# Scan states written as contiguous runs, with a ScalarE copy into batch order for the row product

## The chip, the cores and the metric

The kernel runs on one core of a Trainium2 chip. The metric is the device time of one execution in microseconds, the median of several. TensorE is PE below (its weight loads PEld), VectorE is DVE, ScalarE is ACT, GpSimd is POOL and SyncE, which issues the DMAs, is SP.

## The reference, cut to what matters

A decoder layer on x of shape (32, 256, 256) (batch, time, width): attention, then a recurrent mixer over the 256 time steps, then a quantized dense layer, each with its own layernorm and residual. The change is in the recurrence. Its inputs of all steps are worked out ahead, since only `state` is carried through nonlinear work:

```python
def step(carry, xs):
    r, state = carry
    qt, kt, vt = xs
    r = decay * r + kt * vt
    retained = (qt * r).reshape(B, D)
    inp = retained @ Wi.T + bi
    gate = jax.nn.sigmoid(inp @ Wg.T + bg)
    blended = gate * state + (1.0 - gate) * inp
    state = jnp.tanh(blended @ A.T + inp @ Bm.T)
    out = state @ Wo.T + bo
    return ((r, state), out)
```

So x + out (with its row normalized afterwards) needs, per step and in order, the product gate * state, a product with A, and a tanh. `out` hangs on nothing that a later step needs.

## The kernel before

There are three stages, one after the other on every engine. The first goes over the 32 batches and does attention, the gates and, for all steps, the part of the tanh's argument that does not depend on the state (`drive`). The second is the scan over time, 256 steps in groups of 16 (`step16`), and the third is the quantized layer.

In the scan, width lies on the 128 partitions in two halves k, and the 32 batches are columns. The steps of one `step16` have the number q from 0 to 15. One step is this ring:

- DVE (`step16` of the vector block) waits for the last state and multiplies it with the gates: `uh`, both halves in one instruction, rounded to 16 bits (L1072); `u`, the same product in float32, one instruction per half (L1074); and `ul` = `u` - `uh`, one per half (L1077). Then, in the time left, it does one of four pieces of row work for an older chunk (`row_work`, L1045 to L1057): residual add, bn_stats with bn_aggr, normalize, absolute maximum.
- PE does 12 matmuls with `uh` and 8 with `ul` (L681, 128x32 each) against parts of A, on top of the drive that lies in the PSUM bank already. Ahead of them, while DVE works, it does a quarter of an older chunk's product with Wo, two float32 matmuls (`rows_quarter`, L650), and at q%4 = 2 also two transposes of drive rows for the next four steps (`turn_drive`, L660).
- ACT takes the tanh from PSUM into the state (L737; every ACT copy goes through the helper at this line). After q%4 = 1 it also copies the gates of four coming steps into `gnow`, the tile `attn` (shown as attn<-gate).

The states of 16 steps lie in `state`, which is the tile `xres`, of shape [128, 2, 2, 256]: q//8, half k, then 256 columns. A chunk c is four steps of equal parity within eight, 4 steps x 32 batches = 128 rows of output. The row product uses a chunk's 128 columns as weights, so their order is the order of the output's partitions, and residual load and output store are written for the order (batch, step). That is why `state_of(q)` puts a step's 32 batches four elements, or 16 bytes, apart:

```python
return state[:, q // 8, :, P * (q % 2):P * (q % 2 + 1)]\
    .rearrange("p k (b t) -> p k b t", t=4)[:, :, :, q % 8 // 2]
```

The order of work on each engine is written out by hand, with semaphores between engines. PE waits for `state_ready` before the first quarter of a chunk; chunk c is multiplied in the four steps from q = 4(c+2) on. `xhat` is a tile of the first stage, not used in the scan.

Of the kernel before, what the change touches and what calls it, by code (L numbers as in the profile page):

```python
# [14 lines left out]
P = 128  # L15
B = 32
S = 256
# [3 lines left out]
KD = D // P  # L21
# [60 lines left out]
def wait(eng, sem, value):  # L82

    if isinstance(value, int) and value <= 0:
        return
    eng.wait_ge(sem, value)
# [28 lines left out]
def bass_decoder_layer(nc, x, ctx_in, wq, bq, wk, bk, wv, bv, wo, bo, Wi, bi, Wg, bg, A, Bm, Wo, bo2, decay,  # L115
                       w8, wscale, bias, row_masks, out):
    with ExitStack() as st:
        def sb(name, shape, dt=F32):
            return st.enter_context(nc.sbuf_tensor(name, shape, dt))
# [4 lines left out]
        def sem(name):  # L124
# [39 lines left out]
        xhat = sb("xhat", [P, KD, D])  # L164
# [35 lines left out]
        scol = sb("scol", [P, KD])  # L200
        dblk, xblk = cin[:, :, 0, :], xin[:, :, :, :].rearrange("p i k d -> p (i k) d")
        state = xres
        gnow = attn[:, :, :].rearrange("p k (t b) -> p k t b", b=B)

        turned_y = [cin[:, 0], cin[:, 1], attn[:, :, :], attnT[:, :, :]]
# [5 lines left out]
        mbank, sbank, pvbank, tbank = bank[0:2], bank[2:4], bank[4][:, 0:S], bank[5]  # L211
# [7 lines left out]
            max_scores max_taken max_row scores_ready probs_ready pv_ready pv_copied sums_inv heads_ready  # L219
            attnT_ready bias_added x2_ready x2_biased x2_stored ln2_stats ln2_moments ln2_eps ln2_rstd xn2_ready  # L220
            csq_ready r_ready gated inp_ready th_ready gate_ready mixed drive_ready drive_stored kv_copied w8_cast
            a_scaled a_parts state_zero gates_ready drive_turned u_high u_full u_low step_summed state_ready rows_ready
            x3_ready ln3_stats ln3_moments ln3_eps ln3_rstd xn3_ready amax_ready
            own_max max_spread all_max scale_ready scale_inv scol_ready
            ff_rounded ff_turned ff_copied ff_summed ff_first ff_second ff_back out_ready
# [3 lines left out]
        V = lambda n: sems[n]  # L229
# [36 lines left out]

        def state_of(q):

            return state[:, q // 8, :, P * (q % 2):P * (q % 2 + 1)]\
                .rearrange("p k (b t) -> p k b t", t=4)[:, :, :, q % 8 // 2]  # L270

        def rows8(n, i):

# [85 lines left out]
        def _(sp):  # L359
# [6 lines left out]
            def load_weights():  # L366

                load(wq_sb[:, :, :], wq.rearrange("(k p) n -> p k n", p=P))
                for k in range(KD):
                    load(bq_c[:, k:k + 1], bq[k * P:(k + 1) * P].rearrange("(p a) -> p a", a=1))  # L370
                load(masks[:, :], row_masks)
                for (dst, _, _), src in zip(turned, (Wi, Wg, A, Bm, Wo)):
                    load_later(dst, src.rearrange("(k p) n -> p k n", p=P))
                for dst, src in ((wo_sb, wo), (w8_raw, w8)):
                    load_later(dst[:, :, :], src.rearrange("(k p) n -> p k n", p=P))
                for dst, src in ((bi_c, bi), (bg_c, bg), (bias_c, bias), (ws_c, wscale.rearrange("n a -> (n a)"))):
                    for k in range(KD):
                        load_later(dst[:, k:k + 1], src[k * P:(k + 1) * P].rearrange("(p a) -> p a", a=1))
                for k in range(KD):
                    load_later(decay_c[:, k:k + 1], decay[0, H // KD * k:H // KD * (k + 1), :]  # L380
                               .rearrange("h (a b) -> h a b", a=1).broadcast_to((H // KD, HD, 1)))
                for dst, src in ((bo_row, bo), (bo2_row, bo2)):
                    load_later(dst[:, :], src.rearrange("(a n) -> a n", a=1).broadcast_to((P, D)))
# [84 lines left out]
        def _(pe):  # L468
# [174 lines left out]
            def rows_quarter(n, c, part):  # L643

                half, k = part // 2, part % 2
                if part == 0:

                    pe.wait_ge(V("state_ready"), n * 16 + (8 * (c // 2) + 7 + c % 2))
                    wait(pe, V("x3_ready"), n * 4 + (c - 1))
                ins = pe.matmul(sbank[c % 2][:, half * P:(half + 1) * P], state[:, c % 4 // 2, k, c % 2 * P:(c % 2 + 1) * P],  # L650
                                WoT[:, k, half * P:(half + 1) * P], start=(k == 0), stop=(k == KD - 1))
                if part == 3:
                    ins.then_inc(V("rows_ready"), 1)
# [10 lines left out]
            def step16(n, last=False):  # L664
                for q in range(16):
                    i, q4 = q // 4, q % 4
                    acc = mbank[i % 2][:, 0:KD * P].rearrange("p (m t b) -> p m t b", m=KD, b=B)[:, :, q4, :]
                    if q4 == 2 and not (last and i == 3):
                        turn_drive(n, i + 1)

                    if not (isinstance(n, int) and 4 * n + i < 2):
                        rows_quarter(n, i - 2, q4)

                    pe.wait_ge(V("u_high"), n * 16 + (q + 1))
                    for rhs, ws in ((uh, 3), (ul, 2)):
                        for k in range(KD):
                            if rhs is ul:
                                pe.wait_ge(V("u_low"), n * 32 + (2 * q + k + 1))
                            for w in range(ws):
                                for m in range(KD):  # L680
                                    ins = pe.matmul(acc[:, m], Apart[:, w, k, m * P:(m + 1) * P], rhs[:, q % 2, k, :],  # L681
                                                    start=False, stop=(rhs is ul and k == KD - 1 and w == ws - 1),
                                                    skip_group_check=True)
                    ins.then_inc(V("step_summed"), 1)
# [4 lines left out]
            for c in (-2, -1):  # L689
                for part in range(4):  # L690
                    rows_quarter(S // 16, c, part)
# [43 lines left out]
        def _(act):  # L735
            def copy(dst, src, signal, func=ACT.Copy, **kw):
                act.activation(dst, src, func, **kw).then_inc(V(signal), 1)  # L737
# [108 lines left out]
            def gates(n, i):  # L846

                wait(act, V("u_full"), n * 32 + (8 * i - 8))
                at = 4 * (i % 2)
                copy(gnow[:, :, at:at + 4, :], gate[:, :, bass.ds(n * 16 + 4 * i, 4), :], "gates_ready")  # L850

            def step16(n, last=False):
                for q in range(16):
                    i, q4 = q // 4, q % 4

                    act.wait_ge(V("step_summed"), n * 16 + (q + 1))
                    copy(state_of(q),
                         mbank[i % 2][:, 0:KD * P].rearrange("p (m t b) -> p m t b", m=KD, b=B)[:, :, q4, :],
                         "state_ready", ACT.Tanh)
                    if q4 == 1 and i < 3:  # L860
                        gates(n, i + 1)
                    if q4 == 1 and i == 3 and not last:
                        gates(n + 1, 0)

            gates(0, 0)
            for n in range(S // 16):
                step16(n, last=(n == S // 16 - 1))


            act.wait_ge(V("scol_ready"), 1)  # L870

# [15 lines left out]
        def _(dve):  # L887
# [143 lines left out]
            dve.wait_ge(V("x2_stored"), 16 * B)  # L1031
            dve.wait_ge(V("pv_ready"), 4 * B)
            dve.memset(state_of(15), 0.0).then_inc(V("state_zero"), 1)
            dve.wait_ge(V("state_zero"), 1)

# [24 lines left out]
            def step16(n):  # L1060
                for q in range(16):
                    i, j = q // 4, q % 2
                    last = state_of((q - 1) % 16)

                    summed, *halves = (v if isinstance(n, int) else dve.compute_val(v)
                                       for v in (n * 16 + q, n * 32 + (2 * q + 1), n * 32 + (2 * q + 2)))

                    if isinstance(n, int) and n == 0 and q == 0:
                        dve.wait_ge(V("gates_ready"), 1)
                    g = gnow[:, :, q % 8, :]  # L1070
                    wait(dve, V("state_ready"), summed)
                    dve.tensor_tensor(uh[:, j], g, last, ALU.mult).then_inc(V("u_high"), 1)  # L1072
                    for k in range(KD):
                        dve.tensor_tensor(u[:, j, k], g[:, k], last[:, k], ALU.mult).then_inc(V("u_full"), 1)  # L1074
                    for k in range(KD):
                        dve.wait_ge(V("u_full"), halves[k])
                        dve.tensor_tensor(ul[:, j, k], u[:, j, k], uh[:, j, k], ALU.subtract).then_inc(V("u_low"), 1)  # L1077
                    lag, piece = ((3, 0), (3, 1), (4, 3), (3, 2))[q % 4]
                    if not (isinstance(n, int) and 4 * n + i < lag):
                        row_work(n, i - lag, piece)  # L1080
# [68 lines left out]
```

## Time and profile before

| | |
|---|---|
| median of 3 runs | 1354.29 us (1353.31 to 1354.75) |
| the profiled execution | 1354.15 us |
| its span, first to last instruction | 1352.3 us |
| granted clock of PE, mean over the span | 0.909 |
| PE busy | 1222.0 us (90%) |
| DVE busy | 1008.3 us (75%) |
| ACT busy | 630.7 us (47%) |
| POOL busy | 341.8 us (25%) |

A granted clock of 1 is 2.4 GHz and of 0.5 is 1.2 GHz. Busy time counts what an engine's instructions cover; the ends of matmuls are modelled. The lines name the source line, the engine, the output and input tiles and the shapes.

### The profile page before, as it was taken

What the parts mean: (1) busy time and instruction counts of PE and PEld (TensorE: products, weight loads), DVE (VectorE), ACT (ScalarE), POOL (GpSimd) and SP (SyncE); (2) the same over time, 40 slices, a digit from 0 to 9 for tenths busy, and PEclk for the clock granted to TensorE, in tenths of its full rate; (3) what the DMA queues carried; (4) which work ended last, traced back from release to release, by engine and by line L of the source; (5) the groups of instructions that cost most, each with busy time, mean ns of one, the idle gap of its engine ahead of it and who ended that gap; (6) DMA issues with size and microseconds to landing.
All of it is one profiled execution on the core that took longest, in us unless ns stands there. A gap on an engine that the chain in (4) does not pass through costs nothing.

```text
span 1352.3 us, 32897 instructions
## 1 busy us (share of the span) xinstructions
PE 1222.0 (90%) x12281; PEld 904.0 (67%) x12281; DVE 1008.3 (75%) x3371; ACT 630.7 (47%) x1481; POOL 341.8 (25%) x491
## 2 busy tenths in 40 slices
PE   2768999999999999999999999986888888888878
PEld 2435676766777666677666766665777777777778
DVE  2757787788778778878877877544777777777778
ACT  1235555655655665565565555642222222222236
POOL 1112232323224233322422322220111111111151
PEclk7779999999999999999999999997787776887879
DMA  7453465354445446445444543111111111111115
GB/s 126 68 93 68 88 98 114 76 106 96 98 96 95 108 87 98 105 84 101 92 107 88 97 106 67 50 39 59 45 49 49 49 49 47 47 48 46 45 51 204
DMA packets 152388, 109.55 MB, mean 81 GB/s; under 512 B 15014, under 2 KB 148134, under 8 KB 152230
## 3 DMA queue, kind: packets, MB, share of 16 engines
q1 hardware_dynamic: 150240, 107.33, 36.8%
q8 instruction: 99, 1.62, 0.5%
q14 instruction: 59, 0.48, 0.2%
q10 hardware_dynamic: 1990, 0.12, 0.1%
HBM read 69.39 MB, written 37.75 MB: 79 GB/s over the span
## 4 chain that ended last, share of the span: by engine, by line
PE 80%; DVE 8%; ACT 5%; DMA 3%; issue 3%; SPq 0%; POOL 0%; ACTq 0%; DVEq 0%; POOLq 0%
PE bank L681 14%; PE bank L497 13%; PE bank L510 9%; PE bank L531 9%; PE bank L629 8%; PE bank L543 8%; PE bank L489 5%; ACT xres L737 5%; DVE uh L1072 4%; PE bank L596 4%; PE bank L518 2%; PE bank L573 2%; PE bank L660 2%; PE bank L650 1%; DMA pool<-q_parts 1%
## 5 line engine op out<-in xcount | busy, mean ns | idle before, releaser
L955 DVE TENSOR_REDUCE mx<-bank 128x2 f32<-128x512 f32 x512 | 345.6, 681 | 185.9 <-PE bank L543 182.0
L737 ACT ACTIVATE pool<-bank 128x512 f32<-128x512 f32 x512 | 306.2, 600 | 311.3 <-PE bank L531 306.4
L543 PE MATMUL bank<-ka,pool 96*128 96x256 bf16 x1024 | 200.0, 277 | 36.7 <-DMA pool<-q_parts 25.9
L737 ACT ACTIVATE xres<-bank 128x64 f32<-128x64 f32 x256 | 73.1, 286 | 284.7 <-PE bank L681 284.7
L531 PE MATMUL bank<-pool,kb 97*128 97x512 bf16 x512 | 196.6, 386 | 0.3 <-ACT pool L737 0.3
L543 PEld LDWEIGHTS bank<-ka,pool 96*128 96x128 bf16 x1024 | 99.1, 99 | 127.9 <-DMA pool<-q_parts 27.4
L681 PE MATMUL bank<-uh,Apart 128*128 128x32 f16 x3072 | 124.8, 184 | 54.8 <-DVE uh L1072 50.0
L681 PEld LDWEIGHTS bank<-uh,Apart 128*128 128x128 bf16 x3072 | 100.2, 101 | 104.1 <-DVE uh L1072 102.0
L650 PE MATMUL bank<-WoT,xres 128*128 128x128 f32 x512 | 147.0, 382 | 0.0
L510 PE MATMUL bank<-pool,vst 128*32 128x256 f32 x2048 | 138.3, 387 | 5.3 <-DVE attn L901 2.6
L1072 DVE TENSOR_TENSOR uh<-attn,xres 128x64 f16<-128x64 f32 x256 | 69.7, 272 | 80.9 <-ACT xres L737 76.5
L312 POOL TENSOR_TENSOR qres<-qf,qpart 128x512 f32<-128x512 f32 x32 | 37.2, 1162 | 280.5 <-ACT qpart L737 280.5
L650 PEld LDWEIGHTS bank<-WoT,xres 128*128 128x128 f32 x512 | 103.3, 253 | 0.0
L681 PE MATMUL bank<-ul,Apart 128*128 128x32 f16 x2048 | 101.3, 185 | 0.0
L337 POOL TENSOR_SCALAR ln<-ln 128x1 f32<-128x1 f32 x64 | 17.3, 270 | 328.3 <-DVE ln L1050 328.3
L510 PEld LDWEIGHTS bank<-pool,vst 128*32 128x32 f32 x2048 | 56.4, 109 | 55.7 <-issue 18.6
L1074 DVE TENSOR_TENSOR u<-attn,xres 128x32 f32<-128x32 f32 x512 | 85.6, 209 | 0.0
L320 POOL TENSOR_SCALAR ln<-ln 128x2 f32<-128x2 f32 x64 | 14.1, 221 | 279.0 <-DVE ln L914 279.0
L531 PEld LDWEIGHTS bank<-pool,kb 97*128 97x128 bf16 x512 | 49.9, 98 | 50.9 <-issue 37.3
L1077 DVE TENSOR_TENSOR ul<-u,uh 128x32 f16<-128x32 f32 x512 | 79.4, 189 | 0.0
L681 PEld LDWEIGHTS bank<-ul,Apart 128*128 128x128 bf16 x2048 | 76.0, 101 | 0.0
L327 POOL TENSOR_TENSOR xres<-xres,bo_row 128x256 f32<-128x256 f32 x64 | 70.6, 1123 | 10.2 <-DVE xn L920 9.2
(128 smaller groups left out, 2232.3 us busy)
## 6 DMA issues: line engine op xcount, KB each, us to landing
pool<-q_parts SPq DMA_DIRECT2D x192, 128.0 KB, 4.9
q_parts<-qpart SPq DMA_DIRECT2D x32, 384.0 KB, 2.7
xin<-in_x_dram SPq DMA_DIRECT2D x32, 256.0 KB, 3.0
xres<-in_x_dram SPq DMA_DIRECT2D x32, 256.0 KB, 3.1
cin<-in_ctx_dram SPq DMA_DIRECT2D x32, 256.0 KB, 3.7
x_rows<-xres SPq DMA_DIRECT2D x32, 256.0 KB, 2.1
drive_rows<-drive SPq DMA_DIRECT2D x32, 256.0 KB, 2.2
cin<-drive_rows SPq DMA_DIRECT2D x64, 128.0 KB, 2.0
```

The lines of the kernel that those rows point to most:

```text
L497: ins = pe.matmul(dst[:, m * S:(m + 1) * S], w[:, k, m * P:(m + 1) * P], act[:, k, :], start=(k == 0), stop=(k == KD - 1))
L510: ins = pe.matmul(pvbank[32 * j:32 * (j + 1), :], vst[:, r, kt, :], prob[:, k4 % 2, kt, j, :], start=(kt == 0), stop=(kt == KD - 1), skip_ ...
L531: pe.matmul(sbank[step % 2][:, :], kb[0:MROW + 1, r, kt * P:(kt + 1) * P], qx[0:MROW + 1, r, h:h + 2, :], start=True, stop=True).then_inc( ...
L543: ins = pe.matmul(mbank[step % 2][:, e * S:(e + 1) * S], qx[0:MROW, r, h + e, m * P:(m + 1) * P], ka[0:MROW, r, :], start=True, stop=True)
L629: ins = pe.matmul(dbank[1][:, m * D:(m + 1) * D], act[:, k, m * P:(m + 1) * P], w[:, k, :], start=(act is inp and m == 0 and k == 0), stop ...
L650: ins = pe.matmul(sbank[c % 2][:, half * P:(half + 1) * P], state[:, c % 4 // 2, k, c % 2 * P:(c % 2 + 1) * P], WoT[:, k, half * P:(half + ...
L681: ins = pe.matmul(acc[:, m], Apart[:, w, k, m * P:(m + 1) * P], rhs[:, q % 2, k, :], start=False, stop=(rhs is ul and k == KD - 1 and w == ...
L737: act.activation(dst, src, func, **kw).then_inc(V(signal), 1)
L955: dve.tensor_reduce(mx[:, s.ring(MAXES, 2), H * m + h:H * m + h + 2], mbank[step % 2][:, :].rearrange("p (e q) -> p e q", e=2), AX_X, ALU. ...
L1072: dve.tensor_tensor(uh[:, j], g, last, ALU.mult).then_inc(V("u_high"), 1)
L1074: dve.tensor_tensor(u[:, j, k], g[:, k], last[:, k], ALU.mult).then_inc(V("u_full"), 1)
L1077: dve.tensor_tensor(ul[:, j, k], u[:, j, k], uh[:, j, k], ALU.subtract).then_inc(V("u_low"), 1)
```

## The change

`state_of(q)` now gives 32 neighbouring columns, in the order (step, batch). A second tile in the memory of `xhat`, `by_batch`, holds two chunks in the order (batch, step). ACT fills it with one copy of 128x256 elements per chunk (`sort_states`): for an even chunk after the tanh of q%8 = 6, for an odd one after the tanh of the next q%8 = 0, and once more at the end; 64 copies in all. Each waits for the states of its chunk and for the row product of the chunk two before. The row product reads its weights from `by_batch` and waits for the new semaphore `state_sorted`. The sizes of all other operations stay.

```diff
+        by_batch = xhat[:, :, :].rearrange("p i (k n) -> p i k n", k=KD)
...
         def state_of(q):
 
-            return state[:, q // 8, :, P * (q % 2):P * (q % 2 + 1)]\
-                .rearrange("p k (b t) -> p k b t", t=4)[:, :, :, q % 8 // 2]
+            at = B * (4 * (q % 2) + q % 8 // 2)
+            return state[:, q // 8, :, at:at + B]
...
                 if part == 0:
 
-                    pe.wait_ge(V("state_ready"), n * 16 + (8 * (c // 2) + 7 + c % 2))
+                    pe.wait_ge(V("state_sorted"), n * 4 + (c + 1))
                     wait(pe, V("x3_ready"), n * 4 + (c - 1))
-                ins = pe.matmul(sbank[c % 2][:, half * P:(half + 1) * P], state[:, c % 4 // 2, k, c % 2 * P:(c % 2 + 1) * P],
+                ins = pe.matmul(sbank[c % 2][:, half * P:(half + 1) * P], by_batch[:, c % 2, k, :],
                                 WoT[:, k, half * P:(half + 1) * P], start=(k == 0), stop=(k == KD - 1))
...
+            def sort_states(n, c, steps):
+
+                act.wait_ge(V("state_ready"), n * 16 + steps)
+                wait(act, V("rows_ready"), n * 4 + (c - 1))
+                copy(by_batch[:, c % 2, :, :],
+                     state[:, c % 4 // 2, :, c % 2 * P:(c % 2 + 1) * P].rearrange("p k (t b) -> p k b t", b=B),
+                     "state_sorted")
+
             def step16(n, last=False):
                 for q in range(16):
...
+                    if q % 8 == 0 and 4 * n + i > 0:
+                        sort_states(n, i - 1, 4 * i)
+                    if q % 8 == 6:
+                        sort_states(n, i - 1, 4 * i + 3)
...
             for n in range(S // 16):
                 step16(n, last=(n == S // 16 - 1))
-
+            sort_states(S // 16, -1, 0)
```

## Rows read from the trace of the kernel before

**Rows 1.** One line's answer: ns min/median/max, first and last start in us.
```profile
L1072 DVE TENSOR_TENSOR uh<-attn,xres x256: 269/271/280, 923.9 to 1293.5; 128x64 f16<-128x64 f32 x128
```

**Rows 2.** Three stretches: busy us of PE, PEld, DVE, ACT, POOL; granted clock; DMA.
```profile
941.00:1290.00 349.00, 298.57 (x5462) 252.12 (x5461) 271.87 (x1513) 83.65 (x302) 52.70 (x120) 0.77 0.16 47
1050.00:1058.00 8.00, 7.72 (x133) 6.45 (x132) 6.31 (x37) 1.74 (x7) 1.72 (x4) 0.50 0.18 52
1059.00:1065.00 6.00, 4.71 (x103) 3.96 (x104) 4.81 (x29) 1.38 (x5) 0.86 (x2) 1.00 0.18 46
```

**Rows 3.** Timeline of one step at full clock: start, length, instruction.
```profile
1060.01 0.27 DVE L1072 TENSOR_TENSOR uh<-attn,xres 128x64 f16<-128x64 f32 x1 [0.34 <-ACT xres L737]
1060.20 0.33 DVE L1074 TENSOR_TENSOR u<-attn,xres 128x32 f32<-128x32 f32 x2
...
1060.34 0.47 PE L681 MATMUL bank<-uh,Apart 128*128 128x32 f16 x12 [0.36 <-DVE uh L1072]
1060.45 0.31 DVE L1077 TENSOR_TENSOR ul<-u,uh 128x32 f16<-128x32 f32 x2
...
1060.69 0.39 PE L681 MATMUL bank<-ul,Apart 128*128 128x32 f16 x8
...
1061.12 0.29 ACT L737 ACTIVATE xres<-bank 128x64 f32<-128x64 f32 x1 [1.14 <-PE bank L681]
...
1061.20 0.18 DVE L1050 BATCH_NORM_AGGREGATE ln<-ln 128x2 f32<-128x6 f32 x1
...
1061.44 0.28 DVE L1072 TENSOR_TENSOR uh<-attn,xres 128x64 f16<-128x64 f32 x1
...
1061.77 0.47 PE L681 MATMUL bank<-uh,Apart 128*128 128x32 f16 x12 [0.20 <-DVE uh L1072]
```

**Rows 4.** Timeline of two steps at half clock.
```profile
1054.22 0.27 DVE L1072 TENSOR_TENSOR uh<-attn,xres 128x64 f16<-128x64 f32 x1 [0.37 <-ACT xres L737]
...
1054.90 0.41 PE L681 MATMUL bank<-ul,Apart 128*128 128x32 f16 x8
...
1056.04 0.53 PE L681 MATMUL bank<-uh,Apart 128*128 128x32 f16 x12
...
1056.41 0.37 PE L681 MATMUL bank<-ul,Apart 128*128 128x32 f16 x8
...
1056.62 0.77 PE L650 MATMUL bank<-WoT,xres 128*128 128x128 f32 x2
...
1057.14 0.27 DVE L1072 TENSOR_TENSOR uh<-attn,xres 128x64 f16<-128x64 f32 x1 [0.38 <-ACT xres L737]
```

**Rows 5.** DVE's groups by form: busy us, mean ns of one, idle before.
```profile
L1074 DVE TENSOR_TENSOR u<-attn,xres 128x32 f32<-128x32 f32 x512 | 85.6, 209 | 0.0
L1077 DVE TENSOR_TENSOR ul<-u,uh 128x32 f16<-128x32 f32 x512 | 79.4, 189 | 0.0
...
L1045 DVE TENSOR_TENSOR pool<-bank,xin 128x256 f32<-128x256 f32 x64 | 26.7, 417 | 0.3 <-PE bank L650 0.3
...
L1025 DVE TENSOR_TENSOR mix<-inp,Apart 128x512 f32<-128x512 f32 x1 | 0.7, 691 | 0.0
```

**Rows 6.** ACT's groups by form.
```profile
L737 ACT ACTIVATE xres<-bank 128x64 f32<-128x64 f32 x256 | 73.1, 286 | 284.7 <-PE bank L681 284.7
L737 ACT ACTIVATE pvs<-bank 128x256 f32<-128x256 f32 x128 | 48.7, 380 | 1.0 <-PE bank L510 1.0
...
L737 ACT ACTIVATE inp<-bank,bi_c 128x256 f32<-128x256 f32 x64 | 26.7, 474 | 3.8 <-PE bank L497 3.8
L737 ACT ACTIVATE th<-bank,bg_c 128x256 f32<-128x256 f32 x64 | 26.7, 473 | 5.8 <-PE bank L497 5.8
...
L737 ACT ACTIVATE attn<-gate 128x256 f32<-128x256 f32 x64 | 26.2, 409 | 0.0
...
L737 ACT ACTIVATE vst<-bank 128x32 f32<-128x32 f32 x32 | 6.2, 194 | 3.6 <-PE bank L602 3.6
```

**Rows 7.** The page's group of the `uh` matmuls.
```profile
L681 PE MATMUL bank<-uh,Apart 128*128 128x32 f16 x3072 | 124.8, 184 | 54.8 <-DVE uh L1072 50.0
```

More of the change, by code:

```diff
@@ L221, in bass_decoder_layer @@
             csq_ready r_ready gated inp_ready th_ready gate_ready mixed drive_ready drive_stored kv_copied w8_cast
-            a_scaled a_parts state_zero gates_ready drive_turned u_high u_full u_low step_summed state_ready rows_ready
+            a_scaled a_parts state_zero gates_ready drive_turned u_high u_full u_low step_summed state_ready state_sorted rows_ready
             x3_ready ln3_stats ln3_moments ln3_eps ln3_rstd xn3_ready amax_ready
```

## The prediction

> **What bounds the kernel now.** I began with the page: PE is busy for 90% of the span of 1352.3 us. Shares say little here, because the change touches only the second of three stages, the scan over 256 time steps. It runs from 924 to 1293.5 us: the first and the last of the 256 `uh` products (L1072) start there [rows 1], so 255 steps take 369.5 us, 1.449 us each. Everything before and after is the same program in both kernels.
>
> Next I asked for the granted clock in this stage [rows 2]. From 941 to 1290 its mean is 0.77. It is a mix of the two levels: 0.50 (1.2 GHz) from 1050 to 1058, 1.00 (2.4 GHz) from 1059 to 1065. A mean of 0.77 is (0.77-0.50)/0.50 = 54% of the time at full clock and 46% at half clock. A step has to be costed at both.
>
> Then the timeline of one step at each level. At full clock [rows 3] the step is a ring with one lap of 1.43 us: `uh` starts at 0, PE's first matmul at 0.33, the first of the eight `ul` matmuls at 0.68, the tanh at 1.11, the next `uh` at 1.43. A PE row gives the start of its first matmul and the time to the end of its last; one alone is some 0.19 long (its mean is 184 ns [rows 7]), so the last `uh` matmul starts at 0.33+0.47-0.19 = 0.61 and the last `ul` matmul at 0.68+0.39-0.19 = 0.88. The 12 `uh` matmuls thus start (0.61-0.33)/11 = 0.026 apart, but the first `ul` matmul comes 0.07 after them. PE is waiting there, for DVE. DVE's chain: `u` starts at 0.19, its second half ends at 0.19+0.33 = 0.52, the two `ul` run from 0.44 to 0.75, each half 0.19 long. The first `ul` so ends at 0.63 and PE takes it at 0.68; the second ends at 0.75, PE could take it at 0.80, and three more matmuls at 0.026 make 0.88. So at full clock both DVE's whole chain uh, u, u, ul, ul and the tanh are on the ring.
>
> At half clock [rows 4] two steps take 2.92. In the first the last `ul` matmul starts at 0.68+0.41-0.19 = 0.90 after `uh`. The second is one with `turn_drive` (one step in four, q%4 = 2): from the last matmul of one step (1054.90+0.41-0.19 = 1055.12) to the last of the next (1056.41+0.37-0.19 = 1056.59) PE goes without a pause: 0.92 for two drive transposes and two row matmuls, then 0.55 for the 20 step matmuls, together 1.47. There PE is the bound, not the ring; the other step has the 2.92-1.47 = 1.45 that are left.
>
> **What the change does to one step.** The tanh, `uh` and `u` change their access pattern. The state's 64 elements lay one in every 16 bytes; now the tanh writes, and `uh` and `u` read, two contiguous runs of 32. The rows that price it:
>
> DVE [rows 1, 5]: `uh` (64 elements) takes 0.271, `u` (32) 0.209: 62 ns for 32 more elements, 1.94 ns each. Contiguous operands cost (691-417)/256 = 1.07 ns each (L1025 and L1045), and `ul`, as small as `u` and contiguous, takes 0.189. Adding 32 x 1.07 to `ul` gives 0.223 for a contiguous `uh`; the line through L1045 and L1025 gives 0.212. I take 0.22 for `uh` (0.05 less) and 0.18 for `u` (0.03 less, where `ul` itself would say 0.02). Effect on DVE's chain: `uh` 0.05 earlier, the second `u` another 0.03 (its predecessor is shorter), and its own 0.03: the last `ul` ends at 0.64 instead of 0.75, 0.11 earlier. The bounds are 0.09 and 0.12. PE's first matmul starts at 0.33-0.05 = 0.28; twenty at 0.026 end with a start at 0.28+19x0.026 = 0.77, and DVE's release says 0.64+0.05+3x0.026 = 0.77. Both agree: 0.11 off the full-clock step. At half clock the spacing is 0.029 (0.55 over 19), so the last starts at 0.28+0.55 = 0.83 instead of 0.90: 0.075 with the third digit kept.
>
> ACT [rows 6]: the tanh takes 0.286 for 64 elements. Other ACT instructions from PSUM lie on a line: 0.194 for 32 elements (`vst`, two runs of 16), 0.380 for 256, 0.83 ns each; at 64 this is 0.221. Tanh as a function is no dearer (`th`, 0.473 with a bias, as the bias copy of `inp` takes 0.474). What is left in its form is the strided write, so I take the whole 0.065 as saved. The bounds are 0 and 0.065; that the excess per element (1.0 ns) is what DVE's strided read shows (0.9) speaks for the upper one. The Trainium skill (ScalarE: Activation LUTs, "What ACT_TABLE_LOAD costs") gives 186 ns plus 0.833 ns per element for immediate scale and bias. By that figure a contiguous tanh would be 0.239, the saving 0.047 and the sum below about 4 us smaller; the slope agrees with the rows, whose base is lower.
>
> Sum for a step: full clock 0.11+0.065 = 0.175, from 1.43 to 1.255. Half clock without `turn_drive` 0.075+0.065 = 0.14, from 1.45 to 1.31. Half clock with it: PE's own 1.47 stands and saves nothing. This needs a check of the other steps: the two row matmuls alone [rows 4] hold PE for some 0.6 (0.77 less a drain of 0.19), with 0.55 for the step 1.15, under 1.31; at full clock the four foreign matmuls leave PE idle for 0.20 before the next `uh` matmul even now, against 0.175 less. So half clock saves 3/4 x 0.14 = 0.105 on average. Mean: 0.54 x 0.175 + 0.46 x 0.105 = 0.143 us, and 255 steps give 36.4 us.
>
> **What it adds.** ACT gets 64 copies of 256 elements (`sort_states`), after the tanh of q%8 = 6 and 0. The nearest row is the gates' copy, SBUF to SBUF and contiguous, 0.409 [rows 6]. The new one reads with 128 bytes between neighbours; with the excess of the strided rows (0.8 to 1.0 ns an element) it is up to 0.67. I take 0.65. What hides it is ACT's idle time before the next tanh: in the new full-clock step the tanh starts, ends 0.22 later, its semaphore is seen 0.03 later, and the next tanh is due at 1.255, which leaves 1.0. The gates' copies stand after q%4 = 1, in other steps. Queued behind the copy is only the next tanh, for which the whole ring waits, so if that cover were gone every ns would count 64 times.
>
> PE now waits for `state_sorted` ahead of a chunk's first row matmuls, and behind it stand the step's own 20. An even chunk is sorted after the tanh of q%8 = 6. Counted from that tanh's end, the copy is through at 0.03+0.65+0.05 = 0.73; PE reaches the wait after step 7's matmuls, 0.03+0.77+0.03 = 0.83 later. Odd chunks are sorted after q%8 = 0 and needed four steps on. The back wait of ACT, for `rows_ready` of the chunk two before, is met by matmuls issued ahead of the step whose tanh ACT has just done. At the end, the last copy runs beside the row matmuls of the last chunk but one. DVE's row work behind `ul` starts 0.11 sooner; its longest piece (bn_stats, then bn_aggr) now ends 1.37 after `uh` [rows 3], so 1.26 in a step of 1.255. DVE starts its next instruction some 0.08 before the last ends, so I cost it at nothing; without that it would be 0.02 in one step of four, 1 us. All these edits: 0. SP, POOL and the DMAs get nothing new.
>
> **Sum.** The profiled execution took 1354.15, its span 1352.3, so 1.85 lies around it; the median of the runs is 1354.29, the same within 0.14. 1352.3 - 36.4 + 1.85 = 1317.7.
>
> **The rivals.** The clock comes first as a bound: PE will be a larger share of a shorter step, and which level it is granted I can't read off. All steps at full clock: 255 x 1.255 = 320, 49.5 less, 1304.6. All at half clock: (3x1.31+1.47)/4 = 1.35, 344, 25 less, 1329. Both are within my forecast (chance 0.70, own range 1303 to 1329).
>
> Only DVE gains, the tanh stays at 0.286: its excess could lie in something else of its form, and no row shows a strided write of ACT besides it. 0.54x0.11+0.46x0.75x0.075 = 0.085 a step, 22 us, 1332.5. Chance 0.12.
>
> Only the tanh gains: 0.54x0.065+0.46x0.75x0.065 = 0.0575, 14.7 us, 1339.5. The 1.94 against 1.07 ns speaks against it. Chance 0.03.
>
> Nothing gains: the excess of `uh` and `u` belongs to small two-run operands and not to the stride. Then all that is added is hidden: 1354. For it speaks that L1025 and L1045 are one long run; against it `ul`, of the same size as `u`. Chance 0.08. Two pages of the Trainium skill part here. Advanced Engine Details and Errata ("SBUF Cachelines") wants two accesses on each 16-byte line for full speed, which the old layout never gives, and then the strided rows' excess is this penalty. SBUF — State Buffer ("Door 1: The DMA port swizzle") adds that one can stride for free up to 4 fp32, exactly the old stride; taken at its word it gives this rival. The 1.94 ns row bears out the first.
>
> Slower: the copy is too long. Its 128-byte stride is eight times the old one, and no row shows ACT reading so. If nothing else gains, the next tanh is late once the copy exceeds 1.43-0.285-0.03 = 1.115, and 0.2% (2.7 us, about what a measurement of this kernel can tell from no change) is reached at 1.16, by 64 x 0.04. A copy of 1.5 would cost 64 x 0.385 = 25 us, 1379. With the gain it decides from 1.0 + 36.4/64 = 1.57, almost four times the contiguous copy. Chance 0.04. The remaining 0.03 I leave to a larger gain than 1303.
>
> **Numbers.** Likeliest 1317.7. The range 1303 to 1333 takes in both clock bounds and the DVE-only case, 0.82 in all. Faster by over 0.2%: 0.70+0.12+0.03+0.03 = 0.88; within 0.2%: 0.08; slower: 0.04.
>
> **What would show it.** Right: `uh` near 0.22, `u` near 0.18, tanh near 0.22, 64 copies of 0.4 to 0.67 with no tanh late behind them; full-clock steps of 1.25, and half-clock steps with `turn_drive` still at 1.47, with no idle PE ahead of them. Wrong: `uh` and `u` as before; a tanh of 0.286; an ACT wait that vanishes in the steps after a copy; PE waiting for ACT at the row product; or a clock that is granted less often, so that PE's 1.47 becomes the common step.

## The result and the profile after

The changed kernel takes 1313.07 us (median of 4 runs, 1311.9 to 1315.16), the kernel before 1354.52 in the same comparison: a ratio of 0.9696, 95% interval 0.968 to 0.9713. The forecast was 1317.7 with a range of 1303 to 1333. The profiled execution has a span of 1312.3 us against 1352.3, and the whole difference of 40.0 lies in the scan. The answer for the `uh` product, now line L1085 (min/median/max ns, first and last start), beside [rows 1]:

```profile
L1085 DVE TENSOR_TENSOR uh<-attn,xres x256: 224/226/227, 922.9 to 1252.5; 128x64 f16<-128x64 f32 x128
```

Its 255 steps take 329.6 us instead of 369.6, 1.293 each instead of 1.449. The groups by form of DVE and, below them, of ACT answer to [rows 5, 6]; the last figures are busy us, mean ns, idle before:

```profile
L1090 DVE TENSOR_TENSOR ul<-u,uh 128x32 f16<-128x32 f32 x512 | 75.3, 188 | 0.0
L1087 DVE TENSOR_TENSOR u<-attn,xres 128x32 f32<-128x32 f32 x512 | 73.3, 184 | 0.0
...
L1085 DVE TENSOR_TENSOR uh<-attn,xres 128x64 f16<-128x64 f32 x256 | 57.8, 226 | 65.1 <-ACT xres L738 64.9
```

```profile
L738 ACT ACTIVATE xres<-bank 128x64 f32<-128x64 f32 x256 | 57.1, 223 | 218.2 <-PE bank L682 218.2
L738 ACT ACTIVATE xhat<-xres 128x256 f32<-128x256 f32 x64 | 41.3, 645 | 1.1
...
L738 ACT ACTIVATE attn<-gate 128x256 f32<-128x256 f32 x64 | 26.1, 408 | 0.0
```

`uh` fell from 271 to 226 ns, `u` from 209 to 184, the tanh from 286 to 223. `ul` and the gates' copy, whose patterns did not change, stayed. The sort copies are the second ACT row: 64 of 645 ns, 237 more than the contiguous copy of the same size, 0.93 ns an element.

The timeline of one full-clock step, beside [rows 3]:

```profile
1059.12 0.22 DVE L1085 TENSOR_TENSOR uh<-attn,xres 128x64 f16<-128x64 f32 x1 [0.29 <-ACT xres L738]
1059.26 0.29 DVE L1087 TENSOR_TENSOR u<-attn,xres 128x32 f32<-128x32 f32 x2
...
1059.40 0.47 PE L682 MATMUL bank<-uh,Apart 128*128 128x32 f16 x12 [0.26 <-DVE uh L1085]
1059.48 0.29 DVE L1090 TENSOR_TENSOR ul<-u,uh 128x32 f16<-128x32 f32 x2
...
1059.73 0.37 PE L682 MATMUL bank<-ul,Apart 128*128 128x32 f16 x8
...
1060.13 0.22 ACT L738 ACTIVATE xres<-bank 128x64 f32<-128x64 f32 x1 [1.05 <-PE bank L682]
...
1060.25 0.64 ACT L738 ACTIVATE xhat<-xres 128x256 f32<-128x256 f32 x1
1060.39 0.23 DVE L1085 TENSOR_TENSOR uh<-attn,xres 128x64 f16<-128x64 f32 x1 [0.28 <-ACT xres L738]
```

A lap is 1.27. The last `ul` now ends 0.65 after `uh` starts (1059.48+0.29-1059.12) instead of 0.75, and the tanh starts at 1.01 instead of 1.11. The sort copy of an odd chunk, as here, starts right behind its tanh and ends at 1060.89; the next tanh starts at 1061.43. The copy of an even chunk, after q%8 = 6, has to wait for its own tanh's result and is closer, 0.36 ahead of the next tanh:

```profile
1057.85 0.65 ACT L738 ACTIVATE xhat<-xres 128x256 f32<-128x256 f32 x1
1058.86 0.22 ACT L738 ACTIVATE xres<-bank 128x64 f32<-128x64 f32 x1 [0.36 <-PE bank L682]
```

A half-clock step with `turn_drive`, from the same trace, beside [rows 4]:

```profile
1061.01 0.38 PE L682 MATMUL bank<-ul,Apart 128*128 128x32 f16 x8
...
1062.48 0.38 PE L682 MATMUL bank<-ul,Apart 128*128 128x32 f16 x8
```

From last matmul to last matmul this is 1062.48-1061.01 = 1.47 as before, and PE has no idle time in it (it is busy for all of the 3.00 us from 1061 to 1064, below). Such steps have only become rarer, because of the clock. The step behind it, without `turn_drive`, takes 1.30 from one `uh` (1063.15) to the next (1064.45); the clock rises near its end, but 1.30 is also the median of the nine steps of this kind that lie wholly at half clock.

Two stretches of the scan in the changed kernel, columns as in [rows 2]:

```profile
941.00:1250.00 309.00, 260.62 (x5424) 215.65 (x5422) 248.16 (x1506) 107.62 (x361) 49.85 (x120) 0.95 0.18 53
...
1061.00:1064.00 3.00, 3.00 (x62) 2.70 (x58) 2.40 (x15) 0.75 (x3) 0.86 (x2) 0.50 0.30 87
```

The mean granted clock in this stretch went from 0.77 to 0.95: from 54% of the time at full clock to 90%. No line of the change is about the clock.

### The profile page after: what moved, and what is told of

Its sections match the earlier page's. It is cut to its first block, busy times and chain, and to the rows that moved or that the text cites. A ratio compares the mean times of both kernels' runs of the same rounds, so it can differ in the third digit from the quotient of the medians.

```text
span 1312.3 us, 33023 instructions
## 1 busy us (share of the span) xinstructions
PE 1185.9 (90%) x12281; PEld 868.6 (66%) x12281; DVE 983.9 (75%) x3371; ACT 655.6 (50%) x1545; POOL 338.9 (26%) x491
## 4 chain that ended last, share of the span: by engine, by line
PE 78%; DVE 11%; ACT 4%; issue 3%; DMA 3%; SPq 0%; POOL 0%; ACTq 0%; DVEq 0%; POOLq 0%
PE bank L498 13%; PE bank L682 11%; PE bank L511 10%; PE bank L532 9%; PE bank L630 8%; PE bank L544 8%; PE bank L490 5%; PE bank L597 4%; DVE uh L1085 4%; ACT xres L738 3%; PE bank L574 2%; PE bank L519 2%; DVE ln L1061 2%; DMA pool<-q_parts 1%; PE bank L707 1%
## 5 line engine op out<-in xcount | busy, mean ns | idle before, releaser
L682 PE MATMUL bank<-uh,Apart 128*128 128x32 f16 x3072 | 120.8, 179 | 51.9 <-DVE uh L1085 47.5
L738 ACT ACTIVATE xres<-bank 128x64 f32<-128x64 f32 x256 | 57.1, 223 | 218.2 <-PE bank L682 218.2
L682 PEld LDWEIGHTS bank<-uh,Apart 128*128 128x128 bf16 x3072 | 96.2, 97 | 99.6 <-DVE uh L1085 99.0
L651 PE MATMUL bank<-WoT,xhat 128*128 128x128 f32 x512 | 121.6, 324 | 0.0
L1085 DVE TENSOR_TENSOR uh<-attn,xres 128x64 f16<-128x64 f32 x256 | 57.8, 226 | 65.1 <-ACT xres L738 64.9
L682 PE MATMUL bank<-ul,Apart 128*128 128x32 f16 x2048 | 94.7, 180 | 0.0
L651 PEld LDWEIGHTS bank<-WoT,xhat 128*128 128x128 f32 x512 | 83.2, 206 | 0.0
L1090 DVE TENSOR_TENSOR ul<-u,uh 128x32 f16<-128x32 f32 x512 | 75.3, 188 | 0.0
L1087 DVE TENSOR_TENSOR u<-attn,xres 128x32 f32<-128x32 f32 x512 | 73.3, 184 | 0.0
L682 PEld LDWEIGHTS bank<-ul,Apart 128*128 128x128 bf16 x2048 | 69.5, 97 | 0.0
```

What stands on the lines that cost most here:

```text
L651: ins = pe.matmul(sbank[c % 2][:, half * P:(half + 1) * P], by_batch[:, c % 2, k, :], WoT[:, k, half * P:(half + 1) * P], start=(k == 0), ...
```

## The experiments

Two questions were open. Does each access pattern have a price of its own, and what rule sets it? And did the clock rise by chance, or because the step got shorter? The clocks compared are all of the stretch 941 to 1240 us, columns as in [rows 2]. The kernel before, then the changed one:

```profile
941.00:1240.00 299.00, 256.35 (x4679) 216.36 (x4678) 232.81 (x1295) 71.67 (x260) 44.84 (x102) 0.76 0.16 48
```

```profile
941.00:1240.00 299.00, 252.31 (x5249) 208.85 (x5248) 240.28 (x1459) 104.03 (x349) 48.21 (x116) 0.95 0.18 54
```

By density of PE's work is meant below how many matmuls it does in such a stretch, here 4679 and 5249.

**a0_after**, the changed kernel again, as the measure for the next three.

> The changed kernel itself, run beside the others for comparison. Both theories: 1313 us, scan of 330 us, tanh 0.223, uh 0.226, u 0.184, sort copy 0.645, granted clock in the scan 0.93 to 0.95. What is open is whether the clock of the scan, 0.77 before and 0.95 now, comes back the same in another execution.

Measured 1314.44 us, ratio 0.9705 (0.9689 to 0.972), scan 328.9. The clock came back too: its mean over the whole span was 0.954 to 0.962 in four executions, and 0.908 to 0.914 in seven of the kernel before.

**e1_no_sort**, without the copies:

```diff
-                    pe.wait_ge(V("state_sorted"), n * 4 + (c + 1))
+                    pe.wait_ge(V("state_ready"), n * 16 + (8 * (c // 2) + 7 + c % 2))
...
-                ins = pe.matmul(sbank[c % 2][:, half * P:(half + 1) * P], by_batch[:, c % 2, k, :],
+                ins = pe.matmul(sbank[c % 2][:, half * P:(half + 1) * P], state[:, c % 4 // 2, k, c % 2 * P:(c % 2 + 1) * P],
...
-                    if q % 8 == 0 and 4 * n + i > 0:
-                        sort_states(n, i - 1, 4 * i)
-                    if q % 8 == 6:
-                        sort_states(n, i - 1, 4 * i + 3)
...
-            sort_states(S // 16, -1, 0)
```

> Leaves out the 64 sort copies; the row product reads the contiguous states directly, so the rows of a chunk come out in the order (step, batch), not the reference's. Theory (the copies are hidden in ACT's idle time and PE never waits for them): within 1 us of the changed kernel, 1313. Rival (they push a tanh or the row product now and then): 2 to 6 us faster, 1307 to 1311, with shorter steps at q%8 = 7 and 1.

Measured 1314.65 us, ratio 0.9708 (0.9693 to 0.9722), against 0.9705 for the changed kernel beside it; the scan takes 328.8 us against 328.9. 64 copies of 645 ns are 41 us of ACT's time and cost nothing that can be measured. The rival is out.

**e2_dve_strided and e3_tanh_strided** split the change between writer and readers. Both start from e1. In the first only the readers are strided, in the second only the writer:

```diff
-                    last = state_of((q - 1) % 16)
+                    last = xn2[:, :, P * (q % 2):P * (q % 2 + 1)]\
+                        .rearrange("p k (b t) -> p k b t", t=4)[:, :, :, q % 8 // 2]
```

```diff
-            at = B * (4 * (q % 2) + q % 8 // 2)
-            return state[:, q // 8, :, at:at + B]
+            return state[:, q // 8, :, P * (q % 2):P * (q % 2 + 1)]\
+                .rearrange("p k (b t) -> p k b t", t=4)[:, :, :, q % 8 // 2]
...
-                    last = state_of((q - 1) % 16)
+                    last = xn2[:, :, B * (q % 8):B * (q % 8) + B]
```

> No sort copies; the tanh writes contiguous runs, but uh and u take their second operand, one element in every 16 bytes, from a tile that stays constant in the scan, with the same waits (the recurrence is left out, so the output is not the reference's). Theory (each access pattern has its own price): uh back at 0.271, u at 0.209, tanh 0.223; a full-clock step of 1.273 + 0.089 = 1.36; some 1334 us. Rival (the excess belongs to reading a tile that ACT has just written strided, not to the stride): uh 0.226, u 0.184, 1313 us.

> No sort copies; the tanh writes one element in every 16 bytes as before, while uh and u read contiguous runs of a tile that stays constant in the scan, with the same waits (the recurrence is left out). Theory: tanh back at 0.286, uh 0.226, u 0.184; a full-clock step of 1.273 + 0.063 = 1.336; 1327 to 1330 us. Rival (the tanh is short because its reader is light or the step is short): tanh 0.223, 1313 us.

Measured: e2 1339.68 us, ratio 0.9893 (0.9872 to 0.9914); e3 1331.53, ratio 0.9832 (0.9814 to 0.9849). First the three groups of e2, from the answers for DVE and ACT by form:

```profile
L1083 DVE TENSOR_TENSOR u<-attn,xn 128x32 f32<-128x32 f32 x512 | 85.9, 209 | 0.0
...
L1081 DVE TENSOR_TENSOR uh<-attn,xn 128x64 f16<-128x64 f32 x256 | 69.7, 272 | 66.6 <-ACT xres L738 66.2
...
L738 ACT ACTIVATE xres<-bank 128x64 f32<-128x64 f32 x256 | 57.4, 224 | 282.3 <-PE bank L682 282.3
```

And of e3:

```profile
L1082 DVE TENSOR_TENSOR u<-attn,xn 128x32 f32<-128x32 f32 x512 | 73.7, 185 | 0.0
...
L1080 DVE TENSOR_TENSOR uh<-attn,xn 128x64 f16<-128x64 f32 x256 | 57.8, 226 | 81.5 <-ACT xres L738 77.8
...
L738 ACT ACTIVATE xres<-bank 128x64 f32<-128x64 f32 x256 | 72.6, 284 | 262.4 <-PE bank L682 262.4
```

Each instruction has the duration that its own pattern gives it, whatever the others do. Over the 1314.4 of the changed kernel the strided readers cost 25 us and the strided writer 17. e2 came out some 6 us above what was expected. About 3 of them are the sum's own, since 255 x 0.089 on top of 1314.4 gives 1337. The other 3 go with a lower clock, 0.84 in e2 (0.87 in e3) against 0.95, and with the full-clock steps with `turn_drive`, which take 1.386 in e2 and not 1.36; how they divide was not worked out.

**e4_stride8 and e5_stride32** ask where the price begins and whether it grows. Both start from e1; the states lie two, or eight, elements apart:

```diff
-            at = B * (4 * (q % 2) + q % 8 // 2)
-            return state[:, q // 8, :, at:at + B]
+            at = 4 * (q % 2) + q % 8 // 2
+            return state[:, q // 8, :, 64 * (at // 2):64 * (at // 2 + 1)]\
+                .rearrange("p k (b t) -> p k b t", t=2)[:, :, :, at % 2]
```

```diff
-            at = B * (4 * (q % 2) + q % 8 // 2)
-            return state[:, q // 8, :, at:at + B]
+            at = 4 * (q % 2) + q % 8 // 2
+            return state[:, q // 8, :, :].rearrange("p k (b t) -> p k b t", t=8)[:, :, :, at]
...
-                    pe.wait_ge(V("state_ready"), n * 16 + (8 * (c // 2) + 7 + c % 2))
+                    pe.wait_ge(V("state_ready"), n * 16 + (8 * (c // 2) + 8))
```

> No sort copies (rows of a chunk in another order than the reference's); a step's 32 states lie 8 bytes apart, two on every 16 bytes, for the tanh's write and for the reads of uh and u. Theory, that the excess comes with each 16 bytes that hold a single element: tanh 0.223, uh 0.226, u 0.184, 1313 us. Rival, that any step above one element costs the same: tanh 0.286, uh 0.271, u 0.209, 1354 us. Rival, that it grows with the stride: tanh 0.245, uh 0.24, about 1327 us.

> No sort copies (rows of a chunk in another order than the reference's, from more steps than its own); a step's 32 states lie 32 bytes apart. Theory, a fixed price for each single element on its 16 bytes: the same as the kernel before, tanh 0.286, uh 0.271, u 0.209, about 1354 us. Rival, that the price grows with the stride: tanh 0.32 to 0.35, uh 0.32, u 0.235, 1380 to 1395 us.

Measured: e4 1312.55 us, ratio 0.9696 (0.9681 to 0.971); e5 1357.12, ratio 1.0028 (1.0018 to 1.0038). The groups of e4:

```profile
L1083 DVE TENSOR_TENSOR u<-attn,xres 128x32 f32<-128x32 f32 x512 | 73.4, 184 | 0.0
...
L1081 DVE TENSOR_TENSOR uh<-attn,xres 128x64 f16<-128x64 f32 x256 | 57.8, 226 | 64.1 <-ACT xres L739 64.0
...
L739 ACT ACTIVATE xres<-bank 128x64 f32<-128x64 f32 x256 | 58.3, 228 | 255.0 <-PE bank L683 255.0
```

The groups of e5:

```profile
L1082 DVE TENSOR_TENSOR u<-attn,xres 128x32 f32<-128x32 f32 x512 | 85.6, 209 | 0.0
...
L1080 DVE TENSOR_TENSOR uh<-attn,xres 128x64 f16<-128x64 f32 x256 | 70.3, 275 | 82.7 <-ACT xres L738 78.4
...
L738 ACT ACTIVATE xres<-bank 128x64 f32<-128x64 f32 x256 | 73.0, 285 | 287.2 <-PE bank L682 287.2
```

At 8 bytes DVE pays nothing and ACT 5 ns. At 32 bytes both pay what they paid at 16. So the price is a fixed one for each element that lies alone on its 16 bytes, as far as steps of 4, 8, 16 and 32 bytes show it (12 bytes were not tried); the rivals are out. e5 is 3 to 4 us above the kernel before, and in the traces its scan is 2.5 longer (372.1 against 369.6). Some 2.0 of these come from the wait that its layout needed: an even chunk now waits for the tanh just before, PE's row product stands idle for it, and the mean step at q%8 = 0 rises from 1.435 to 1.499, nearly all of it at half clock, where such a step takes 1.70 instead of 1.45. One such wait (timeline of e5 at q%8 = 0):

```profile
1053.00 0.49 PE L651 MATMUL bank<-WoT,xres 128*128 128x128 f32 x2 [0.37 <-ACT xres L738]
```

**e6_delay** takes the step most of the way back to its old length without touching PE's work:

```diff
+                    dve.tensor_tensor(csq[:, :, B * q:B * q + B] if q < 8 else rT[:, :, B * q - 256:B * q - 224], g, last, ALU.mult)
                     dve.tensor_tensor(uh[:, j], g, last, ALU.mult).then_inc(V("u_high"), 1)
```

> The changed kernel with one more product of the size of uh (into a free tile) ahead of uh in each step, which delays the ring by DVE's cadence of about 0.14 and changes nothing on PE. Theory, that the clock granted in the scan follows from how densely PE works: with steps as long as before the granted clock falls back to 0.75 to 0.80, and the time is 1313 + 255 x 0.14 + 6 for the clock = 1355. Rival, that the clock differed by chance: it stays at 0.93 to 0.95, and the time is 1313 + 36 = 1349.

Measured 1348.41 us, ratio 0.9966 (0.9955 to 0.9976), a full-clock step of 1.408. The clock of the stretch, same columns:

```profile
941.00:1240.00 299.00, 250.54 (x4732) 205.89 (x4729) 245.25 (x1523) 94.01 (x316) 46.07 (x106) 0.79 0.17 49
```

The clock fell to 0.79, and over the whole span it was 0.914 to 0.920 in eight executions, against 0.954 to 0.962 in the four of a0. It was not chance: the shorter step gets the faster clock. The time, though, is the one that the rival named, 1349, and 7 us under the theory's. The scan grew by 35.4 us, from 329.6 to 365.0; the added product costs the full-clock step 0.135, 34.4 us in 255 steps, and that leaves about 1 for the clock and not 6 (why is said below).

**e8_before_filler and e9_after_filler** change how densely PE works and leave the ring's own instructions alone. Both add the same lines, the one to the kernel before, the other to the changed one:

```diff
+                    if q4 != 2:
+                        for k in range(6):
+                            pe.matmul(bank[4][:, B * k:B * (k + 1)], Apart[:, 0, k % 2, 0:P], Apart[:, 1, k % 2, 0:B],
+                                      start=True, stop=True, skip_group_check=True)
                     pe.wait_ge(V("u_high"), n * 16 + (q + 1))
```

> The kernel before, with six further matmuls of 128x32 per step (not at q%4 = 2) into an unused PSUM region, ahead of PE's wait for uh, where PE is idle anyway. The ring is untouched. Theory (the granted clock of the scan follows from how much of a step PE works, and its half-clock steps cost about 0.03 each here): the clock rises from 0.77 towards 0.9 and the scan gets 3 to 5 us shorter in spite of more work, 1350. Rival (the clock follows only the length of the step): clock 0.77, 1354 us.

> The changed kernel with the same six further matmuls. Theory: the clock rises from 0.94 to nearly 1, and 1 to 2 us are gained, about 1312.5. Rival: nothing changes, 1314, or the extra matmuls get in the way of the step's own in the half-clock steps, 1315 to 1317.

Measured: e8 1353.03 us (12 runs), ratio 0.9992 (0.9984 to 1.0001); e9 1311.03 (4 runs), ratio 0.9678 (0.9665 to 0.969). The stretch in e8:

```profile
941.00:1240.00 299.00, 256.69 (x5633) 230.74 (x5632) 234.64 (x1302) 72.77 (x261) 45.00 (x104) 0.95 0.17 48
```

And in e9:

```profile
941.00:1240.00 299.00, 272.69 (x6336) 242.00 (x6332) 241.92 (x1467) 105.86 (x353) 48.87 (x118) 1.00 0.19 55
```

With the step as long as before and some 20% more matmuls the clock is 0.95 instead of 0.76. So the length of the step does not set the clock; the clock goes with the density of PE's work. The relation is loose: the changed kernel and e1, e4 and e7, with nearly the same count of matmuls, have 0.95, 0.96, 0.98 and 0.98, and e8 has more matmuls than any of them (5633) at 0.95. The fillers also cut up PE's pauses, so whether the clock follows the number of matmuls or the length of the pauses is not separated by any run here. In the kernel before the faster clock is worth next to nothing: 3 to 5 us were expected and about 1 was measured, not distinguishable from none. The ring was not quite untouched either; its full-clock steps became some 4 ns longer, which is 1 us. In the changed kernel the fillers gain some 2 to 4 us by the ratios (0.9678 against 0.9696 and 0.9705, whose intervals touch) and 1.3 to 2.0 by the scans (327.6 against 328.9 and 329.6). e9 has the lowest median of these kernels, by useless work, but the changed kernel was not run beside it.

**e7_two_copies and e10_three_copies** look for the point from which a sort copy costs, once with one and once with two more copies into free tiles:

```diff
                 wait(act, V("rows_ready"), n * 4 + (c - 1))
+                for spare in (csq, rT):
+                    act.activation(spare[:, :, c % 2 * P:(c % 2 + 1) * P],
+                                   state[:, c % 4 // 2, :, c % 2 * P:(c % 2 + 1) * P].rearrange("p k (t b) -> p k b t", b=B),
+                                   ACT.Copy)
```

> The changed kernel with every sort copy made twice (the first into a free tile). Theory, that a copy is free as long as it ends before the next tanh is due: in the trace a copy after q%8 = 6 ends 0.36 and one after q%8 = 0 ends 0.54 ahead of the next tanh; a second one adds 0.55 of ACT time, so 0.2 x 32 + 0.01 x 32 = 7 us more, 1320, with the tanh late in these steps alone. Rival, that the copies are on the ring: 64 x 0.55 = 35 us more, 1348.

> The changed kernel with every sort copy made three times. With two the tanh after q%8 = 6 came 0.08 late and the other not at all. A third adds 0.545 to each: 32 x (0.08 + 0.545) + 32 x 0.5 = 36 us over 1314, so 1350, if from there on every ns of ACT counts on the ring. Rival (ACT's copies slip past the ring, or the ring catches up later): under 1330.

Measured: e7 1317.16 us, ratio 0.9725 (0.9703 to 0.9747); e10 1350.45, ratio 0.9973 (0.9963 to 0.9983). ACT's timeline in e7, from the tanh of q%8 = 6 on:

```profile
1056.39 0.22 ACT L738 ACTIVATE xres<-bank 128x64 f32<-128x64 f32 x1 [0.74 <-PE bank L682]
1056.65 0.65 ACT L857 ACTIVATE csq<-xres 128x256 f32<-128x256 f32 x1
1057.19 0.65 ACT L738 ACTIVATE xhat<-xres 128x256 f32<-128x256 f32 x1
1057.74 0.22 ACT L738 ACTIVATE xres<-bank 128x64 f32<-128x64 f32 x1
1059.00 0.23 ACT L738 ACTIVATE xres<-bank 128x64 f32<-128x64 f32 x1 [1.05 <-PE bank L682]
```

The tanh behind two copies starts 1.35 after the one before, 0.08 late, and only there; 32 x 0.08 = 2.6 us, as measured (1317.2 against 1314.4). The copies cost less than the 7 us expected because the next tanh starts about 0.1 before the copy ahead of it ends, and the sum had it wait for the end. A third copy costs 33 us more, 0.52 for each of 64: in e10 the full-clock step at q%8 = 7 takes 1.87 and that at q%8 = 1 takes 1.73, the others 1.27 as without. So the cover is real and has an edge, and by these steps there are two: after q%8 = 6 up to some 1.1 us of copy is free, after q%8 = 0 up to some 1.25. Between them every ns counts 32 times, past both 64 times. e10 also bears on the clock: six of its eight laps are as short as in the changed kernel, its mean lap is 1.434, and the granted clock of the stretch is 0.76. The length of the common lap does not set the clock.

## Why the prediction was right, and where it missed

The time was in the range, 4.6 us below the likeliest value. That it came this near is in part luck: the step's gain at the old mix of clocks was put 2 us too high and the clock's share was left out, and the two errors have opposite signs. By its own steps:

- **Prices of the patterns.** `uh` 0.22 forecast, 0.226 measured; `u` 0.18 and 0.184; tanh 0.22 and 0.223. The tanh was the weakest inference, a residue against a line through other shapes; e3 shows it to be the strided write. The ScalarE page's formula (the Trainium skill, ScalarE: Activation LUTs, "What ACT_TABLE_LOAD costs") would have made it 0.239; the measured value lies nearer to the line through the rows.
- **The ring at full clock.** Forecast 0.175 off the step, measured 0.16 (1.43 to 1.27). The term that was too large is DVE's chain: 0.11 was taken, and the last `ul` ends 0.10 earlier by the timelines. It is the sum of an `uh` and two `u` that each kept 4 to 6 ns more than I gave them.
- **Half clock.** The steps with `turn_drive` stand at 1.47, as forecast, with no idle PE. The others fell from 1.45 to 1.30 by the starts of `uh` (forecast 1.31).
- **The copies.** 0.65 forecast, 0.645 measured; hidden, as e1 shows. The rival on the slower side was priced as 64 times what exceeds the cover; e7 and e10 found the edges near where one was put (1.0 was the forecast room, some 1.1 and 1.25 were found) and past both the price as stated.
- **The clock.** Here a term was missing. I kept the mix of 54% and named the clock only as a bound. With the old mix the measured steps give 0.54 x 1.273 + 0.46 x (3x1.300+1.466)/4 = 1.305 against 0.54 x 1.427 + 0.46 x 1.455 = 1.440 of before: 34.4 us, 2 less than the forecast 36.4. The rest of the 40.0, some 5.6 us, is the clock's: at 90% full the mean step is 1.280, which would be 6.4. That is the miss: a shorter ring with the same matmuls makes PE denser, and the clock rose with it, as e6 and e8 show from both sides. One trace did not settle which way the clock would go, but a share kept at its old value was itself an assumption, and the sum should have named it as one.
- **Nothing gains.** Of the two pages that part here, the measurements side with the Trainium skill's Advanced Engine Details and Errata ("SBUF Cachelines"): two elements on 16 bytes run at full speed on DVE and within 5 ns of it on ACT (e4), one does not, at 16 or 32 bytes alike (e5). What the Trainium skill's SBUF — State Buffer ("Door 1: The DMA port swizzle") says of four fp32 as a free stride does not hold here: at exactly that stride DVE pays 45 ns for 64 elements and ACT 63.

Why the clock is worth some 6 us in the changed kernel and hardly 1 in the one before can be read from the medians of the steps in their traces. Before, a step is 1.43 at full clock, 1.45 at half clock, and 1.47 at half clock with `turn_drive`: on average half clock costs 0.03 a step. In the changed kernel the three are 1.27, 1.30 and 1.47, and it costs 0.07. The three steps of four without `turn_drive` lose 0.02 to 0.03 in both kernels; the difference is the fourth, where PE still needs 1.47 while the ring has come down from 1.43 to 1.27.

In what remains of the full-clock lap PE and DVE are nearly in balance: PE's 20 matmuls alone would have the last one start at 0.28+19x0.026 = 0.77 after `uh`, and it starts at 0.61+0.37-0.19 = 0.79. So a shorter `u` or `ul` alone could give at most 0.02 a step, an estimate that no run tested. By the same chain a shorter `uh` or tanh would still count in full; runs show it for the tanh alone, whose 0.06 came back in e3 (a full-clock step of 1.33 against 1.27).

## What to carry to other kernels

In a loop whose laps are short, cost the access pattern of each small operation on the ring, and move the reordering into one larger copy on an engine that idles; it may be slow per element as long as it ends before its engine's next turn. Two float32 elements on each 16 bytes were here as good as a contiguous run (5 ns more on ACT), so interleaving by two is all but free where interleaving by four is not. When a change shortens waits around PE, price both clock levels and do not take the old mix for granted: here the share of the higher one rose.

## What the hardware showed that I had not expected

- At the steps tried, strided float32 accesses have a fixed price for each element alone on its 16 bytes: on DVE's read 0.7 to 0.8 ns (45 ns for 64, 25 for 32), on ACT's write 1.0 (63 for 64), on ACT's read with 128 bytes between neighbours 0.93 (237 for 256, against a contiguous copy of the same size; no run varied this one). From 16 to 32 bytes it grew by 4 ns of 45 for `uh` and by nothing for `u` and the tanh.
- The granted clock of the scan moved with PE's density: 0.76 (before, e5 and e10), 0.79 (e6), 0.84 (e2), 0.87 (e3), 0.95 to 0.98 (after, e1, e4 and e7; 0.95 also before with filler), 1.00 (after with filler). Six useless matmuls of 128x32 in three steps of four made the changed kernel some 0.2 to 0.3% faster, at the edge of what the intervals tell apart.
